# Attention loop of a Mamba and cross-attention kernel: tiles in pairs, denominators as a second TensorE product

## The chip, the cores and the metric

One core of a Trainium2 chip. The metric is the device time of one launch in microseconds; lower is better. Engines are called by the names of the profile: PE is TensorE (PEld its weight loads), DVE is VectorE, ACT is ScalarE, POOL is GpSimd, SP is SyncE, which issues the DMAs here.

## The reference

Two layers on x of shape (16, 512, 256). Layer 0 puts 64 projected context tokens in front of each sequence and runs four Mamba blocks over it (in-projection, short convolution, selective scan of 16 states on 512 channels, gate, out-projection, residual), and then an RMS norm. Layer 1 is a cross-attention of 16 heads of 16 channels onto the 64 context tokens, followed by an MLP:

```python
attn = jax.nn.softmax(jnp.einsum('bhqd,bhkd->bhqk', q, k) * scale, axis=-1)
o = jnp.einsum('bhqk,bhkd->bhqd', attn, v).transpose(0, 2, 1, 3).reshape(B, N1, C1)
x = x + (o @ Wproj + bproj)
h = jax.nn.gelu(layernorm(x, ln3_w, ln3_b) @ W1 + b1, approximate=False)
x = x + (h @ W2 + b2)
```

All data is fp32. Only the first two of these lines are touched by the change.

## The kernel before

The 16 sequences go in four blocks of four. A block runs 16 scan steps (four layers by four sequences), then the attention and the MLP of its four sequences; the scan stage of the next block begins inside the MLP. Each engine has its own instruction stream, written out by hand in its order, and semaphores are the only link between them. Counters carry the order: `av` counts DVE's attention steps, `asc` ScalarE's, `apl` GpSimd's, `adone` TensorE's attention jobs, and `aread[k]` the reads of PSUM bank k. A list of jobs fixes which job uses which of the eight banks and in which turn.

The attention of a block has eight units, one for each sequence b and each half m of 128 channels (eight heads). A unit has four tiles j of 32 channels, two heads each; a tile is 128 x 512, where the 512 columns are four groups of 128 queries by two heads by 64 keys. So a loop has 32 tiles.

- Ahead of the loop `masked` (on DVE, L1310) spreads the keys of a unit over a block-diagonal operand Kbd, one such pass per unit, two of them before the loop and six inside. L1321 does the same for the values (Vbd) with `v_mask`.
- TensorE, `scores` (L723): for two tiles at a time, eight products with 32 rows of the array each, into two of banks 0 to 3.
- DVE takes the maximum over the 64 keys (L1341, into `mx`) and subtracts it (L1345, into `prob`).
- ScalarE takes the exponential in place (`exponent`, L1095).
- DVE sums (L1332) and takes the reciprocal (L1335) in `normaliser`, one tile later.
- GpSimd multiplies the 512 columns by the reciprocals (`attend`, L1458).
- TensorE turns the tile (`turn`, L734: four transposes, banks 4 and 5), five tiles behind the scores (`TURN_LAG`). ScalarE evicts it into the ring `pT` of eight tiles (`turned`, in `from_bank`, L1033).
- TensorE multiplies by the values (`pv`, L745), six tiles behind: one product of 128 rows by 32 columns, into the 32 rows of the output that belong to the tile. After four of them ScalarE evicts the unit into `oT` (`product_out`, also L1033).

Between the tiles stand the last steps for the block's fourth sequence: `final(3)` (L1285), its mean, `centre` (L1294, L1298), variance (`root`, L1033 and L1038), `scaled` (L1305), and the queries of sequences 2 and 3 (`product`, L674, evicted by `query`). Behind the loop come the output projections (`proj`, L674), the norm and the MLP (`up` L674, `down` L806). SP loads the MLP's second weights once the last Kbd is built (L1587), and the next block's first weights after the query of sequence 3.

TensorE's order in the loop before, by slots x of one tile:

```python
for x in slots:
    if x % 2 == 0 and x < len(tiles):
        scores(x)
    ...
    if 0 <= x - TURN_LAG < len(tiles):
        turn(x - TURN_LAG)
    if x >= PV_LAG:
        pv(x - PV_LAG)
```

Of the kernel before, what the change touches and what calls it, by code (L numbers as in the profile page):

```python
# [5 lines left out]
ALU = mybir.AluOpType  # L6
ACT = mybir.ActivationFunctionType
AX = mybir.AxisListType

P = 128  # L10
# [85 lines left out]
TURN_LAG, PV_LAG = 5, 6  # L96
TILE_BANKS = {"score": (0, 1, 2, 3), "turn": (4, 5), "pv": (6, 7)}
# [107 lines left out]
def program(nc, xT, ctxT, w_early, ip_x, ip_z, xp_w, dt_w, op_w, a_log, d_par, pre_w1, pre_w2, cst,  # L205
            cst_attention, avec, wq, wk, wv, wp, w1, w2, b2, kept, c_rows, out):
    ctx = ExitStack()
    with ctx:
# [8 lines left out]
        csts = sb("csts", [P, 289])  # L217
# [4 lines left out]
        one_at_bias = csts[:, 288:289]  # L222
# [61 lines left out]
        mx = view(2, 8)  # L284
        den = view(2, 8)
        rden = view(2, 8)
# [28 lines left out]
        acst = view(424)  # L315
# [9 lines left out]
        head_mask, v_mask = acst[:, 384:392], acst[:, 392:424]  # L325
# [69 lines left out]
        ends = list(jobs)  # L395
        tiles = [(b, m, j) for b, m in units for j in range(4)]
        slots = range(len(tiles) + PV_LAG)
        extra = {5: [("mean", 3)], 9: [("q", 2, 0)], 11: [("q", 2, 1)], 14: [("var", 3)], 20: [("q", 3, 0)], 22: [("q", 3, 1)]}
        for x in slots:
            s = [("score", *t) for t in tiles[x:x + 2]] if x % 2 == 0 else []  # L400
            e = extra.get(x, [])
            t = [("turn", *tiles[x - TURN_LAG])] if 0 <= x - TURN_LAG < len(tiles) else []
            p = tiles[x - PV_LAG] if x >= PV_LAG else (None, None, None)
            jobs += s + e + t + ([("pv", *p[0:2])] if p[2] == 0 else [])
            ends += s + e + t + ([("pv", *p[0:2])] if p[2] == 3 else [])
# [5 lines left out]
        jobs, ends = jobs + last, ends + last  # L411
        ended = {j: i for i, j in enumerate(ends)}
        bank_of, turn_of, on_bank, turns = {}, {}, [0] * 8, {k: -1 for k in TILE_BANKS}
        for i, j in enumerate(jobs):
            if i < four or i >= eight:
                k = i % 4 if i < four else (i - eight) % 5
            elif j[0] != "proj" and j[0][-1] != "3":
                kind = j[0] if j[0] in TILE_BANKS else "turn"
                turns[kind] += 1
                k = TILE_BANKS[kind][turns[kind] % len(TILE_BANKS[kind])]  # L420
            else:
                k = (i - four) % 8
            bank_of[j], turn_of[j] = k, on_bank[k]
            on_bank[k] += 1
        adone = sem("attention_job_done")
        aread = [sem(f"attention_job_read{i}") for i in range(8)]

# [32 lines left out]
        def per_tile(i):  # L460
            return [f"max{i}"] + ([f"sum{i - 1}", f"rec{i - 1}"] if i else [])

        vector_order = ["ccen0", "csq0", "csq1", "cn0", "cn1", "kbd00", "kbd01"]
        for i in range(len(units)):
            for r in range(4):
                vector_order += per_tile(4 * i + r) + (["fin30", "fin31"] if 4 * i + r == 1 else [])
            vector_order += {0: ["cen3", "csq_3"], 3: ["xn30", "xn31"]}.get(i, [])
            if i + 2 < len(units):
                vector_order.append("kbd{}{}".format(*units[i + 2]))
        av = Steps(sem("attention_vector"), vector_order + ["sum31", "rec31"]  # L470
                   + ["den0", "dsq0", "den1", "dsq1", "den2", "dsq2", "yn00", "yn01", "den3", "dsq3"]
                   + [f"yn{b}{k}" for b in (1, 2, 3) for k in range(KD)])
        asc = Steps(sem("attention_scalar"),
                    ["crs", "cb0", "cb1", "cb0d", "cb1d", "sq3", "rs3"] + [f"e{i}" for i in range(15)] + ["rv3"]
                    + [f"e{i}" for i in range(15, 18)] + ["xb30", "xb31"] + [f"e{i}" for i in range(18, 32)]
# [3 lines left out]
        apl = Steps(sem("attention_pool"), [f"p{i}" for i in range(32)])  # L479
# [62 lines left out]
        def _(pe):  # L542
# [155 lines left out]
            def attention(bk, then):  # L698
# [15 lines left out]
                def scores(x):  # L714
                    b, m, j0 = tiles[x]
                    pe.wait_ge(av.sem, av.upto(bk, f"kbd{b}{m}"))
                    for j in (j0, j0 + 1):
                        await_reads(pe, bk, ("score", b, m, j), [("q", b, m)])
                    for r in range(4):
                        for j in (j0, j0 + 1):  # L720
                            rows = slice(32 * j, 32 * j + 32)
                            o = abank(("score", b, m, j))[:, r * P:(r + 1) * P].rearrange("p (a k) -> p a k", a=2)
                            i = nc.tensor.matmul(o, q[rows, b, m, r * P:(r + 1) * P],  # L723
                                                 Kbd[rows, KD * b + m, 2 * j:2 * j + 2, :], start=True, stop=True)
                            if r == 3:
                                i.then_inc(adone, 1)
# [11 lines left out]
                def pv(x):  # L738
                    b, m, j = tiles[x]
                    job = ("pv", b, m)  # L740
                    if j == 0:
# [5 lines left out]
                    if j == 3:  # L747
                        t.then_inc(adone, 1)
# [947 lines left out]
```

## Time and profile before

| | |
|---|---|
| median of 3 runs | 8749.79 us (8738.89 to 8761.13) |
| profiled execution: span from first to last instruction | 8758.3 us |
| mean granted TensorE clock | 0.943 of full |
| PE busy | 7541.7 us (86%) |
| DVE busy | 6915.6 us (79%) |
| POOL busy | 6082.7 us (69%) |
| ACT busy | 5521.0 us (63%) |

The span is the profiled execution's own time as the profile gives it; what lies around it is not shown. The shares are over the whole span, most of which is the scan stage. The attention loop is run four times, once per block, and has to be read from its own windows.

### The profile page before, as it was taken

Reading aid. Unit: us, or ns where it says so; the run is one execution under the profiler, and the core shown is the slowest. Engines: PE = TensorE matmul, PEld = TensorE weight load, DVE = VectorE, ACT = ScalarE, POOL = GpSimd, SP = SyncE. Lnnn points to the kernel's source line nnn. Section 1 sums busy time; section 2 is a strip of 40 time slices with the busy share of each in tenths; the row PEclk is TensorE's granted clock in tenths of the full one; section 3 lists DMA queues with packets and bytes.
Section 4 is the critical chain, followed back from the end, with each engine's and each line's share of the span. In section 5 each row is a group of like instructions: output and inputs, shape, how many; then the busy total and the mean of one; then the engine's idle time right before and its main releaser. Section 6 shows DMA issues by size and latency. Waiting matters only on the chain. (4 is left out here: it accounts for less than half of the span.)

```text
span 8758.3 us, 163471 instructions
## 1 busy us (share of the span) xinstructions
PE 7541.7 (86%) x67488; PEld 5200.9 (59%) x67488; DVE 6915.6 (79%) x6906; ACT 5521.0 (63%) x8491; POOL 6082.7 (69%) x3204
## 2 busy tenths in 40 slices
PE   7886788888888888888888888888889888888879
PEld 4664466666664666666654666666654666666655
DVE  5887788888875588888875688888874688888873
ACT  5665676666654566666653666666654666667643
POOL 5883488888871588888861588888861588888861
PEclk8997899999999999999999999999999999999989
DMA  1111111111100111111100111111100111111100
GB/s 62 51 51 63 41 46 43 46 43 51 56 28 25 55 46 43 46 48 56 48 32 20 53 46 43 46 52 56 43 32 22 52 46 43 53 55 46 43 32 15
DMA packets 133156, 388.71 MB, mean 44 GB/s; under 512 B 49580, under 2 KB 78188, under 8 KB 95552
## 3 DMA queue, kind: packets, MB, share of 16 engines
q1 hardware_dynamic: 132416, 378.25, 12.0%
q8 instruction: 537, 8.80, 0.4%
q14 instruction: 203, 1.66, 0.1%
HBM read 364.97 MB, written 13.24 MB: 43 GB/s over the span
## 5 line engine op out<-in xcount | busy, mean ns | idle before, releaser
L1167 DVE TENSOR_TENSOR_SCAN arena<-arena,ps 128x512 f32<-128x512 f32 x4608 | 5493.0, 1254 | 1019.2 <-issue 822.1
L1418 POOL TENSOR_TENSOR arena<-arena 128x1024 f32<-128x1024 f32 x2240 | 5262.7, 2363 | 1115.4 <-DVE arena L1167 1087.0
L863 ACT ACTIVATE arena<-arena,rate 128x512 f32<-128x512 f32 (+1 forms) x4608 | 3040.6, 713 | 583.8 <-DVE arena L1167 579.3
L572 PEld LDWEIGHTS ps<-csts,arena 128*128 128x128 f32 x17920 | 2115.6, 146 | 514.3 <-issue 423.0
L572 PE MATMUL ps<-csts,arena 128*128 128x128 f32 x17920 | 2354.8, 283 | 4.8 <-POOL arena L1418 4.7
L555 PE MATMUL ps<-arena 32*128 32x128 f32 x36864 | 1434.8, 295 | 919.5 <-DVE arena L1167 910.1
L555 PEld LDWEIGHTS ps<-arena 32*128 32x128 f32 x36864 | 1213.0, 196 | 1176.6 <-DVE arena L1167 591.5
L1439 POOL TENSOR_TENSOR arena<-arena 128x512 f32<-128x512 f32 x288 | 372.2, 1292 | 797.9 <-ACT arena L997 564.9
L608 PE MATMUL ps<-arena 128*128 128x512 f32 x1152 | 661.3, 705 | 36.1 <-DVE arena L1177 21.3
L613 PE MATMUL ps<-arena 128*128 128x512 f32 x1120 | 554.4, 618 | 60.6 <-ACT arena L1005 49.2
L904 ACT ACTIVATE arena<-ps 128x512 f32<-128x512 f32 x280 | 167.1, 597 | 673.4 <-PE ps L572 672.9
L648 PE MATMUL ps<-arena 128*128 128x512 f32 x1120 | 570.4, 616 | 0.0
L1197 DVE SCALAR_TENSOR_TENSOR ps<-arena,ps 128x512 f32<-128x512 f32 x576 | 426.5, 741 | 67.1 <-ACT ps L950 62.2
L608 PEld LDWEIGHTS ps<-arena 128*128 128x128 f32 x1152 | 245.6, 231 | 283.8 <-issue 217.6
L674 PE MATMUL ps<-arena 128*128 128x512 f32 (+2 forms) x896 | 385.3, 572 | 3.1 <-ACT arena L1033 3.1
L1458 POOL TENSOR_TENSOR arena<-arena 128x512 f32<-128x512 f32 x128 | 141.8, 1109 | 339.7 <-DVE arena L1335 339.7
L1384 DVE TENSOR_TENSOR arena<-ps,arena 128x256 f32<-128x256 f32 x64 | 27.2, 425 | 420.9 <-PE ps L806 404.6
L1005 ACT ACTIVATE arena<-ps 128x512 f32<-128x512 f32 x288 | 169.7, 589 | 274.1 <-PE ps L634 274.1
L613 PEld LDWEIGHTS ps<-arena 128*128 128x128 f32 x1120 | 194.7, 192 | 239.3 <-issue 142.9
L629 PE MATMUL ps<-arena 33*128 33x512 f32 x576 | 320.4, 659 | 0.0
L619 PE MATMUL ps<-arena 128*80 128x512 f32 x576 | 301.8, 631 | 8.9 <-ACT arena L957 4.9
L1427 POOL TENSOR_TENSOR arena<-csts,arena 128x512 f32<-128x512 f32 x288 | 301.6, 1049 | 0.0
(108 smaller groups left out, 6548.3 us busy)
## 6 DMA issues: line engine op xcount, KB each, us to landing
arena<-c_rows SPq DMA_DIRECT2D x288, 1024.0 KB, 4.6
arena<-ip_x SPq DMA_DIRECT2D x20, 512.0 KB, 3.9
arena<-ip_z SPq DMA_DIRECT2D x20, 512.0 KB, 4.0
arena<-op_w SPq DMA_DIRECT2D x20, 512.0 KB, 3.9
hT<-xT SPq DMA_DIRECT2D x16, 512.0 KB, 3.6
arena<-w SPq DMA_DIRECT2D x8, 1024.0 KB, 5.1
out<-arena SPq DMA_DIRECT2D x64, 128.0 KB, 1.7
arena<-xp_w SPq DMA_DIRECT2D x20, 160.0 KB, 2.5
```

Source lines behind the costliest of these rows:

```text
L555: i = nc.tensor.matmul(o, dtxT[rows, c, b, :], diagB[rows, quad, b, :].rearrange("p (i s) -> p i s", s=Q), start=True, stop=True)
L572: i = nc.tensor.matmul(acc[:, b * P:(b + 1) * P], hs[:, place(n, v) + s, b * P:(b + 1) * P], eye, start=False, stop=(v + 1) % CU == 0 and ...
L608: i = nc.tensor.matmul(o, ipx[:, k, c * P:(c + 1) * P], xn[:, k, :], start=k == 0, stop=k == KD - 1)
L613: i = nc.tensor.matmul(o, ipz[:, k, c * P:(c + 1) * P], xn[:, k, :], start=k == 0, stop=k == KD - 1)
L629: i = nc.tensor.matmul(o, dtw[0:DR + DS + 1, c * P:(c + 1) * P], xdbl[0:DR + DS + 1, :], start=True, stop=True)
L648: i = nc.tensor.matmul(o, opw[:, k, c * P:(c + 1) * P], zs[:, m % ZS, k, :], start=k == 0, stop=k == KI - 1)
L674: last = nc.tensor.matmul(o, lhs, rhs, start=i == 0, stop=i == len(parts) - 1)
L863: nc.scalar.activation(o, i, ACT.Exp, scale=rate[:, ph.layer(n), g:g + 1]).then_inc(decay.sem, 1)
L1167: nc.vector.tensor_tensor_scan(hs[:, place(n, v) + g % 2, :], dA[:, g % RING, :], quad[:, g % Q::Q], init[:, n % 2, g:g + 1] if ph.main() ...
L1197: i = nc.vector.scalar_tensor_tensor(o, w, taps[:, c, k:k + 1], acc_c, ALU.mult, ALU.add)
L1418: nc.gpsimd.tensor_tensor(hs[:, a:a + 2, :], hs[:, a:a + 2, :], Crep[:, 2 * pair:2 * pair + 2, :], ALU.mult).then_inc(prod.sem, 1)
L1439: nc.gpsimd.tensor_tensor(dtx, dt_of(m, c), xs[:, m % 2, c, :], ALU.mult).then_inc(dtx_ready.sem, 1)
```

## The change

The loop goes by pairs of tiles, and one DVE or ScalarE instruction handles both tiles of a pair: maximum, subtraction and exponential have 1024 columns, over two banks of PSUM in the first two cases. The scores of a pair lie in banks 0 and 1 or 2 and 3, and a counter of its own (`scores_read`) tells that DVE has read them. The sum, the reciprocal and GpSimd's product on the tiles are gone: tiles are turned and multiplied unnormalised. TensorE gets a second product per tile, `v_mask` by the same turned tile, into bank 7; it leaves each head's denominator on all 16 rows of that head. ScalarE takes the logarithm of that bank into `rden` and then the exponential of its negative, and GpSimd multiplies `oT` of the unit by `rden`. The turn has one bank (4), queries, mean and variance share bank 5, the weighted product has bank 6. GpSimd builds all eight Kbd ahead of its loop instead of DVE. `v_mask` moves to the constants that stay loaded. The turn lies two slots (pairs) behind the scores, a unit's products four slots behind its first scores.

```diff
-TURN_LAG, PV_LAG = 5, 6
-TILE_BANKS = {"score": (0, 1, 2, 3), "turn": (4, 5), "pv": (6, 7)}
+TURN_LAG, UNIT_LAG = 2, 4
+TILE_BANK = {"turn": 4, "q": 5, "mean": 5, "var": 5, "pv": 6, "den": 7}
+EXTRA = {1: ("q", 2, 0), 2: ("mean", 3), 3: ("q", 2, 1), 5: ("var", 3), 9: ("q", 3, 0), 11: ("q", 3, 1)}
...
+        pairs = tiles[::2]
+        slots = range(len(pairs) + UNIT_LAG)
+        unit_at = {2 * u + UNIT_LAG: u for u in range(len(units))}
...
                 def scores(x):
-                    b, m, j0 = tiles[x]
-                    pe.wait_ge(av.sem, av.upto(bk, f"kbd{b}{m}"))
-                    for j in (j0, j0 + 1):
-                        await_reads(pe, bk, ("score", b, m, j), [("q", b, m)])
+                    b, m, j0 = pairs[x]
+                    pe.wait_ge(apl.sem, apl.upto(bk, f"kbd{b}{m}"))
+                    await_read(pe, bk, ("q", b, m))
+                    if x < 2:
+                        for k in (2 * x, 2 * x + 1):
+                            pe.wait_ge(aread[k], bk * on_bank[k] + (taken[k] + 1))
+                    else:
+                        pe.wait_ge(scores_read, bk * len(pairs) + (x - 1))
...
-                def turn(x):
-                    b, m, j = tiles[x]
+                def turn(t):
+                    b, m, j = tiles[t]
                     job = ("turn", b, m, j)
-                    pe.wait_ge(apl.sem, apl.upto(bk, f"p{x}"))
+                    pe.wait_ge(asc.sem, asc.upto(bk, f"e{t // 2}"))
...
+                def weighed(u):
+                    b, m = units[u]
+                    await_reads(pe, bk, ("pv", b, m), [("v", b), ("turn", b, m, 3)])
+                    for j in range(4):
+                        t = nc.tensor.matmul(abank(("pv", b, m))[32 * j:32 * j + 32, :], Vbd[:, b, m * 4 + j, :],
+                                             pT[:, (4 * u + j) % 8, :], start=True, stop=True)
+                    t.then_inc(adone, 1)
+                    await_bank(pe, bk, ("den", b, m))
+                    for j in range(4):
+                        t = nc.tensor.matmul(abank(("den", b, m))[32 * j:32 * j + 32, :], v_mask,
+                                             pT[:, (4 * u + j) % 8, :], start=True, stop=True)
+                    t.then_inc(adone, 1)
 
                 for x in slots:
-                    if x % 2 == 0 and x < len(tiles):
+                    if x < len(pairs):
                         scores(x)
-                    for e in extra.get(x, []):
+                    if 0 <= x - TURN_LAG < len(pairs):
+                        turn(2 * (x - TURN_LAG))
+                    if x in EXTRA:
+                        e = EXTRA[x]
...
-                    if 0 <= x - TURN_LAG < len(tiles):
-                        turn(x - TURN_LAG)
-                    if x >= PV_LAG:
-                        pv(x - PV_LAG)
+                    if x in unit_at:
+                        weighed(unit_at[x])
+                    if 0 <= x - TURN_LAG < len(pairs):
+                        turn(2 * (x - TURN_LAG) + 1)
...
+                for x in range(len(pairs) + UNIT_LAG + 1):
+                    if x - 1 in unit_at:
+                        u = unit_at[x - 1]
+                        b, m = units[u]
+                        from_bank(bk, ("pv", b, m), oT[:, b, m, :], ACT.Copy)
+                        if u > 1:
+                            act.wait_ge(apl.sem, apl.upto(bk, "o{}{}".format(*units[u - 2])))
+                        from_bank(bk, ("den", b, m), rden[:, u % 2, :], ACT.Ln)
+                    if x - 1 in EXTRA and EXTRA[x - 1][0] == "q":
+                        query(bk, *EXTRA[x - 1][1:])
...
+                    if 0 <= x - TURN_LAG < len(pairs):
+                        turned(2 * (x - TURN_LAG))
+                    if x < len(pairs):
                         exponent(x)
...
+                    if x - 1 in unit_at:
+                        await_read(act, bk, ("den", *units[u]))
+                        nc.scalar.activation(rden[:, u % 2, :], rden[:, u % 2, :], ACT.Exp, scale=-1.0
+                                             ).then_inc(asc.sem, 1)
+                    if 0 <= x - TURN_LAG < len(pairs):
+                        turned(2 * (x - TURN_LAG) + 1)
...
+                for x, (b, m, r) in enumerate(pairs):
+                    k = 2 * (x % 2)
+                    s = ps[:, k:k + 2, :].rearrange("p r (a k) -> p (r a) k", a=8)
+                    await_job(dve, bk, ("score", b, m, r))
+                    nc.vector.tensor_reduce(mx[:, x % 2, :], s, AX.X, ALU.max).then_inc(av.sem, 1)
...
+                for b, m in units:
+                    await_read(pool, bk, ("k", m))
+                    nc.gpsimd.tensor_tensor(Kbd[:, KD * b + m, :, :],
+                                            kT[:, m, b * LC:(b + 1) * LC].unsqueeze(1).broadcast_to([P, 8, LC]),
+                                            head_mask.unsqueeze(2).broadcast_to([P, 8, LC]), ALU.mult
+                                            ).then_inc(apl.sem, 1)
+                for u, (b, m) in enumerate(units):
+                    pool.wait_ge(asc.sem, asc.upto(bk, f"rd{u}"))
+                    nc.gpsimd.tensor_tensor(oT[:, b, m, :], oT[:, b, m, :], rden[:, u % 2, :], ALU.mult
+                                            ).then_inc(apl.sem, 1)
...
-                sp.wait_ge(av.sem, av.upto(bk, "kbd31"))
+                for b in R4:
+                    await_read(sp, bk, ("v", b))
+                    sp.sem_inc(passed, 1)
+                sp.wait_ge(apl.sem, apl.upto(bk, "kbd31"))
```

## Rows read from the trace of the kernel before

**Rows 1.** Windows, one for each attention loop; the header names the columns.

```profile
core 0: us, PE busy (x) PEld busy (x) DVE busy (x) ACT busy (x) POOL busy (x), PEclk, DMA share, GB/s
2637.75:2737.07 99.32, 83.76 (x474) 39.88 (x473) 77.07 (x141) 44.95 (x80) 35.45 (x32) 0.91 0.09 29
4596.70:4697.73 101.03, 85.48 (x473) 40.66 (x472) 77.08 (x141) 45.17 (x80) 35.45 (x32) 0.90 0.09 29
6557.62:6656.31 98.69, 83.82 (x474) 39.88 (x473) 77.07 (x141) 45.05 (x80) 35.44 (x32) 0.91 0.09 30
8512.10:8611.41 99.31, 83.74 (x473) 39.88 (x472) 77.08 (x141) 45.05 (x80) 35.44 (x32) 0.91 0.04 11
```

**Rows 2.** Groups of DVE's instructions in the first loop: busy us, mean ns, idle before.

```profile
L1345 DVE TENSOR_TENSOR arena<-ps,arena 128x512 f32<-128x512 f32 x32 | 22.1, 692 | 3.1 <-DVE arena L1341 0.5
L1332 DVE TENSOR_REDUCE arena<-arena 128x8 f32<-128x512 f32 x32 | 21.6, 676 | 0.0
L1341 DVE TENSOR_REDUCE arena<-ps 128x8 f32<-128x512 f32 x32 | 21.2, 664 | 15.2 <-PE ps L723 15.2
L1335 DVE RECIPROCAL arena<-arena 128x8 f32<-128x8 f32 x32 | 6.5, 203 | 1.1
L1310 DVE TENSOR_TENSOR arena<-arena 128x512 f32<-128x512 f32 x6 | 3.9, 654 | 0.0
...
L1298 DVE TENSOR_TENSOR arena<-arena 128x1024 f32<-128x1024 f32 x1 | 1.2, 1226 | 0.1
```

**Rows 3.** Timeline of DVE, first loop: start us, us, engine, line, [idle before].

```profile
2642.43 2.15 DVE L1285 SCALAR_TENSOR_TENSOR hT<-hT,avecs,arena 128x512 f32<-128x512 f32 x2
...
2714.44 0.69 DVE L1341 TENSOR_REDUCE arena<-ps 128x8 f32<-128x512 f32 x1 [0.35 <-PE ps L723]
...
2719.30 0.69 DVE L1341 TENSOR_REDUCE arena<-ps 128x8 f32<-128x512 f32 x1 [0.36 <-PE ps L723]
```

**Rows 4.** Timeline of PE, first loop; products of fp32 count two passes.

```profile
2637.75 1.72 PE L723 MATMUL ps<-arena 32*128 32x128 f32 x32
...
2667.76 1.16 PE L723 MATMUL ps<-arena 32*128 32x128 f32 x16
...
2722.96 1.16 PE L723 MATMUL ps<-arena 32*128 32x128 f32 x16
...
2733.71 1.05 PE L745 MATMUL ps<-arena 128*32 128x512 f32 x2
2734.69 0.66 PE L734 MATMUL ps<-csts,arena 128*128 128x128 f32 x4
2735.27 1.86 PE L745 MATMUL ps<-arena 128*32 128x512 f32 x4
2737.07 7.13 PE L674 MATMUL ps<-arena 128*128 128x512 f32 x16
```

**Rows 5.** Timeline of ACT, first loop.

```profile
2682.43 1.08 ACT L1033 ACTIVATE arena<-ps 128x512 f32<-128x512 f32 x2 [0.27 <-PE ps L734]
2683.54 0.63 ACT L1038 ACTIVATE arena<-arena 128x512 f32<-128x512 f32 x1
...
2735.44 0.60 ACT L1033 ACTIVATE arena<-ps 128x512 f32<-128x512 f32 x1 [0.97 <-PE ps L734]
```

**Rows 6.** Groups of ACT's instructions, whole run.

```profile
L916 ACT ACTIVATE arena<-hT 128x1024 f32<-128x1024 f32 x72 | 75.7, 1051 | 16.6 <-DVE hT L1207 16.5
```

**Rows 7.** Timeline of POOL around the start of the first loop.

```profile
2642.59 1.44 POOL L1458 TENSOR_TENSOR arena<-arena 128x512 f32<-128x512 f32 x1 [31.91 <-DVE arena L1335]
```

**Rows 8.** Timeline of PEld (weight loads) at the end of the first loop.

```profile
2736.09 0.14 PEld L745 LDWEIGHTS ps<-arena 128*32 128x32 f32 x2 [0.68 <-ACT arena L1033]
```

**Rows 9.** Timeline of PE in the scan stage.

```profile
2602.16 1.17 PE L555 MATMUL ps<-arena 32*128 32x128 f32 x32
2603.27 1.09 PE L572 MATMUL ps<-csts,arena 128*128 128x128 f32 x8
```

**Rows 10.** Windows, columns as in the first group: a loop's start, a scan stretch.

```profile
2638.00:2660.00 22.00, 12.97 (x83) 7.52 (x82) 20.48 (x35) 6.20 (x11) 6.65 (x6) 0.66 0.00 0
...
2300.00:2400.00 100.00, 86.79 (x886) 62.08 (x880) 89.16 (x85) 70.95 (x109) 83.05 (x41) 0.98 0.12 44
```

More of the change, by code:

```diff
@@ L394, in program @@
         jobs += [("ms", 3), ("q", 1, 0), ("q", 1, 1)]
-        ends = list(jobs)
+        ahead_of_loop = len(jobs)
         tiles = [(b, m, j) for b, m in units for j in range(4)]
-        slots = range(len(tiles) + PV_LAG)
-        extra = {5: [("mean", 3)], 9: [("q", 2, 0)], 11: [("q", 2, 1)], 14: [("var", 3)], 20: [("q", 3, 0)], 22: [("q", 3, 1)]}
+        pairs = tiles[::2]
+        slots = range(len(pairs) + UNIT_LAG)
+        unit_at = {2 * u + UNIT_LAG: u for u in range(len(units))}
         for x in slots:
[L400 to L405, printed above, removed]
+            t = tiles[2 * (x - TURN_LAG):2 * (x - TURN_LAG) + 2] if x >= TURN_LAG else []
+            jobs += [("score", *pairs[x])] if x < len(pairs) else []
+            jobs += [("turn", *t[0])] if t else []
+            jobs += [EXTRA[x]] if x in EXTRA else []
+            jobs += [("pv", *units[unit_at[x]]), ("den", *units[unit_at[x]])] if x in unit_at else []
+            jobs += [("turn", *t[1])] if t else []
+        loop_ends = len(jobs)
         last = [("proj", 0, 0), ("proj", 0, 1), ("proj", 1, 0), ("proj", 1, 1), ("mean3", 0), ("proj", 2, 0), ("proj", 2, 1),
@@ L410, in program @@
         last += MLP_ORDER
-        jobs, ends = jobs + last, ends + last
-        ended = {j: i for i, j in enumerate(ends)}
-        bank_of, turn_of, on_bank, turns = {}, {}, [0] * 8, {k: -1 for k in TILE_BANKS}
+        jobs += last
+        ended = {j: i for i, j in enumerate(jobs)}
+        bank_of, turn_of, on_bank = {}, {}, [0] * 8
         for i, j in enumerate(jobs):
+            if j[0] == "score":
+                continue
             if i < four or i >= eight:
                 k = i % 4 if i < four else (i - eight) % 5
[L417 to L420, printed above, removed]
+            elif i < ahead_of_loop:
+                k = 4 + i - four
+            elif i < loop_ends:
+                k = TILE_BANK[j[0]]
             else:
-                k = (i - four) % 8
+                k = (i - loop_ends) % 8
             bank_of[j], turn_of[j] = k, on_bank[k]
             on_bank[k] += 1
+        taken = [sum(bank_of[j] == k for j in jobs[:four]) for k in range(4)]
         adone = sem("attention_job_done")
         aread = [sem(f"attention_job_read{i}") for i in range(8)]
+        scores_read = sem("scores_read")
         def abank(j):
@@ L1103, in product_out, with turned @@
-                def product_out(x):
-                    b, m, j = tiles[x]
-                    from_bank(bk, ("pv", b, m), oT[:, b, m, :], ACT.Copy)
-                for x in slots:
-                    if x == 15:
+                    b, m, j = pairs[x]
+                    act.wait_ge(scores_read, bk * len(pairs) + (x + 1))
+                    nc.scalar.activation(prob[:, m, j:j + 2, :], prob[:, m, j:j + 2, :], ACT.Exp).then_inc(asc.sem, 1)
+                def turned(t):
+                    b, m, j = tiles[t]
+                    if t >= 8:
+                        await_job(act, bk, ("den", *units[t // 4 - 2]))
+                    from_bank(bk, ("turn", b, m, j), pT[:, t % 8, :], ACT.Copy)
@@ new lines, in attend @@
+                for x in range(len(pairs) + UNIT_LAG + 1):
+                    if x - 1 in unit_at:
[7 more added lines that the diff above has]
+                        query(bk, *EXTRA[x - 1][1:])
+                    if x == 6:
```

137 lines of the change are left out of this document (37 added, 100 removed).

## Prediction

> **What bounds the kernel now.** I read the four attention loops first, since the diff touches nothing else that runs long. Cut from the first score product to the first output projection, they take 99.3, 101.0, 98.7 and 99.3 us, 398.3 us in all [rows 1]. The table of DVE's lines says what fills them: DVE is busy 77 of 99 us, and per tile it runs four operations, maximum, subtraction, sum and reciprocal, 0.66 + 0.69 + 0.68 + 0.20 us [rows 2]. TensorE counts 84 us, ScalarE only 45, GpSimd 35 [rows 1].
>
> The timeline of DVE shows how they interlock. In the second half a pair of tiles returns every 4.86 us (2714.44, 2719.30), of which DVE idles 0.36 for the scores [rows 3]. Before that come the passes for the block's fourth sequence: `final` alone holds DVE 2.15 us [rows 3]. So one loop splits into three stretches, by the starts of the scores on TensorE: 30.0 us until those of the sixth pair (2637.75 to 2667.76), 55.2 us for ten more pairs (to 2722.96), and a tail of 14.1 us to the projection at 2737.07 [rows 4]. In that tail the last pair goes through DVE, ScalarE, DVE again, GpSimd, turn, eviction and the weighted product.
>
> **What the change removes.** Per loop DVE loses 32 sums and 32 reciprocals (21.6 + 6.5 us) and six head masks (L1310, 3.9 us); its maxima and subtractions go from 64 instructions to 32 of double size. A two-operand pass of 1024 elements costs 1.23 us where 512 cost 0.65 [rows 2]: about 0.57 per 512 more. I take 0.66 + 0.56 = 1.22 for the maximum and 0.69 + 0.56 = 1.25 for the subtraction; above, they cannot cost more than two small ones, 1.33 and 1.38; below, twice the 0.57 with no fixed cost, 1.14 each. DVE needs about 2.5 us per pair instead of 4.5. GpSimd's 32 normalising passes (35.4 us) become eight masks and eight products.
>
> **What it adds.** ScalarE: the exponential of 1024 elements, 1.05 us by the square of that size [rows 6] (at most two of 0.63, 1.26), still two evictions per pair of 0.6 [rows 5], and per unit of four tiles a logarithm and an exponential of some 0.6 each. Logarithm and exponential already follow each other in this loop with no table load between (2682.43, 2683.54) [rows 5], so none is charged. ScalarE then has roughly 3 us per pair and is no bound. The masks on GpSimd cost 1.0 to 1.4 us each, as the products there do (the first 1.44, the mean 35.45 / 32 = 1.1) [rows 1, 7]; GpSimd sat idle 31.9 us before the first [rows 7], and the scores wait for TensorE's projections until 2637.75 anyway [rows 4]. If that cover went, the first mask would cost at most its 1.4 us. SP now also waits on the V reads and on GpSimd's last mask instead of DVE's; the w2 load behind that wait goes out earlier, as the masks now all run ahead of the loop, and the layer loads behind it keep their own wait on the last query. I cost these moves at nothing.
>
> TensorE gets the large item: four denominator products per unit beside the four weighted ones, and all eight are now issued together, W, between the two turns of a slot. A pass over 512 columns takes 0.43 us (the projection's 16 passes from 2737.07 take 7.13, of which 0.2 is the end of the last) [rows 4], and each product has two passes. One after another, eight products are 16 x 0.43 = 6.9 us. But each writes only 32 columns of the array. Two rows bear on whether such column strips overlap. At the end of the loop two weighted products of neighbouring strips follow each other: the second loads its weights at 2736.09 [rows 8], while the first, begun at 2735.27 [rows 4], streams till 2735.27 + 0.03 + 0.86 = 2736.16. Queued, it would end 0.06 later; it ends at 2737.13, which is 2736.09 + 1.05, the time of one alone [rows 4]. A small overlap of about 0.06 us, but real. And the row strips of the scan stage overlap almost fully: 32 passes of 128 columns, 0.107 us each and 3.4 us in a row, take 1.11 us to the next product [rows 9]. I take W as four passes of 0.43 per strip plus the 0.24 that the scan row shows over its ideal 0.86: **1.95 us**, between 1.95 and 6.95.
>
> The Trainium skill, "TensorEngine Tiling (Array Packing)", section Tiling Modes, says that tiles operate independently, loading weights and multiplying in parallel. Its page "TensorE: Matmul & The Clock Gate", Part 3, gives 2.38 times for three column tiles; as an estimate from this page of the skill W would be 6.9 / 2.38 = 2.9 us and the total some 8725 us. The trace before shows only the 0.06 us.
>
> **The new period.** The turn has one bank now, so turn and eviction alternate, and ScalarE puts an exponential between the two evictions of a slot. Followed round, with hops of 0.05 us, two slots (one unit) close on this chain: scores to DVE 1.24, maximum 1.27, subtraction 1.30, exponential 0.96, the unit's small exponential 0.55, second eviction 0.63, turn 0.585 (2734.69 to 2735.27), W 1.95, turn 0.585 = **9.07 us** [rows 2, 4, 5], against 9.72 before. The steady part gains little; it is a chain of latencies, and no engine is full.
>
> *Start*, to the sixth pair's scores: scores 1.24, pair 0 on DVE 2.5, `final` 2.0, pair 1 2.5, exponential 1.0, the query's eviction 0.6 (it shares bank 5 with the mean), mean 1.85, centring and square 2.5, pair 3 2.5, exponential 1.0, eviction 0.65, turn 0.6, W 1.95, turn 0.6 = 21.5. Before it was 30.0. The clock: in 2638 to 2660 it was 0.66 of full [rows 10], so two thirds of that time stood at the lower level, 1.2 GHz; TensorE's 6.2 us of this chain then cost 0.68 x 6.2 = 4.2 more. I keep that loss. *Middle*: 5 x 9.07 = 45.4 (before 55.2). *Tail*: scores, maximum, subtraction, exponential, small exponential and eviction 5.95, turn and W 2.5, three more turns of 1.4 each with their evictions (0.75 from a turn to its eviction at 2735.44 [rows 4, 5], 0.6 and a hop), and the last W 1.95, together 14.7 (before 14.1). The last scaling on GpSimd hides behind the projections of sequences 0 to 2.
>
> Sum: 21.5 + 4.2 + 45.4 + 14.7 = 85.8 us a loop, 343.2 in four; 398.3 - 343.2 = 55.1 us saved. After the loop TensorE runs the same work from its own queue, so the saving stays. The span of the profiled execution, 8758.3 us, is 8.5 above the median of the three runs, within their scatter; taken from the median: 8749.8 - 55.1 = **8695 us**.
>
> **Rivals.** (1) *Column strips queue.* Then W is 6.95 us, the unit's chain 14.07, and a loop 81.6 + 8 x 5.0 = 121.6; four make 88 us more, 8838 us. For it: the overlap seen is 0.06 us on one kind of pair, and DVE's 28 us of sums and reciprocals would be paid by 8 x 3.4 = 28 us more on an engine that already counts 84 of 99. Against it: those 0.06 us, and the row strips [rows 8, 9]. Each microsecond in W costs 8 x 4 = 32; the sign turns at W = 1.95 + 55.1 / 32 = 3.7 us. Chance 0.11.
>
> (2) *Partial overlap*, W near 2.9 to 3.7: 30 to 55 us of the gain go, 8725 to 8750. Chance 0.09.
>
> (3) *The clock falls through the loop.* TensorE now waits inside every slot; at half clock TensorE's 4.3 us of the unit's chain (1.24 + 0.585 + 1.95 + 0.585) grow by that much, which puts a loop at 81.6 + 8 x 4.36 = 116.5 us and the total 67.7 above the median, 8817. Against it: the scan stage, full of turns with gaps of their own, is granted 0.98 at 87% busy [rows 10]. Chance 0.03.
>
> (4) *The change does less than it says* where the start stays on the same waits (centring for the fourth sequence, then its query) and only the 9.07 against 9.72 is earned: 8 x 0.65 x 4 = 21 us, 8729. Against it, the start's chain above. Chance 0.05.
>
> **How the numbers follow.** The forecast keeps 0.72. Its own range: no clock loss and 1.14 us passes, loop 80, 8672, less 11 us of scatter below the median, **8661**; above, the small passes at their upper bounds cost 4 us a loop, 8711. The range reaches through rivals 2 and 4 to **8750** and leaves (1) and (3) out, 0.14, and the little below it. About 0.3% (26 us) is what a measurement of this kernel tells from no change: faster by more needs 8723 or less. That is the forecast and the near edge of rivals 2 and 4, 0.02: 0.74; the rest of those two is no change: 0.12; slower, rivals 1 and 3: 0.14.
>
> **What would show it.** In the profile after: score groups of TensorE 9 us apart per unit; W 1.9 to 2.2 us, eight products with equal starts by strips; DVE 45 us busy per loop; loops of 80 to 90 us; no table load in the loop. Wrong if W takes 6.9 us, if the granted clock of the loop is below 0.9, or if passes over two banks cost more than two small ones.

## The result and the profile after

The changed kernel takes 8697.67 us (median of 4 runs, 8695.26 to 8707.04) where the kernel before took 8744.34 (4 runs, 8730.24 to 8761.13): a ratio of 0.9954, with a 95% interval of 0.9937 to 0.9971, so some 47 us less. The profiled execution took 8697.11 us, its span 8695.3.

The windows of the four loops, cut as those of before, from the first score product to the first output projection (columns in the header):

```profile
core 0: us, PE busy (x) PEld busy (x) DVE busy (x) ACT busy (x) POOL busy (x), PEclk, DMA share, GB/s
2634.75:2720.85 86.10, 68.05 (x537) 39.51 (x537) 44.08 (x39) 50.63 (x79) 8.88 (x7) 0.90 0.10 31
4573.22:4663.92 90.70, 72.80 (x538) 40.42 (x537) 44.05 (x39) 50.61 (x79) 8.88 (x7) 0.84 0.09 30
6522.67:6612.36 89.69, 70.87 (x538) 39.05 (x537) 44.08 (x39) 50.63 (x79) 8.89 (x7) 0.87 0.10 30
8457.59:8548.28 90.69, 72.79 (x537) 40.41 (x536) 44.06 (x39) 50.62 (x79) 8.88 (x7) 0.84 0.03 10
```

The loops together fall from 398.3 us [rows 1] to 357.2, by 41.1. DVE, which filled 77 us of a loop, now fills 44; no engine is full any more. TensorE's granted clock has gone down, from 0.90 or 0.91 to 0.84 to 0.90.

DVE's groups in the first loop (busy us, mean ns of one, then the idle time before them and what ended it):

```profile
L1342 DVE TENSOR_TENSOR arena<-ps,arena 128x1024 f32<-128x1024 f32 x16 | 19.6, 1225 | 1.4
L1338 DVE TENSOR_REDUCE arena<-ps 128x16 f32<-128x1024 f32 x16 | 19.6, 1223 | 29.7 <-PE ps L730 29.7
L1303 DVE SCALAR_TENSOR_TENSOR hT<-hT,avecs,arena 128x512 f32<-128x512 f32 x2 | 1.4, 744 | 0.0
```

Sums, reciprocals and masks are gone. In their place stands idle time: DVE waits 29.7 us in this loop for scores, where it waited 15.2 [rows 2]. The loop has become a chain of latencies that goes round TensorE, DVE and ScalarE.

TensorE's timeline in the same loop (start us, us; L730 are the scores, L741 the turns, L749 the weighted products, L754 the denominators):

```profile
2655.01 1.06 PE L749 MATMUL ps<-arena 128*32 128x512 f32 x8
2655.89 1.04 PE L754 MATMUL ps<-arena,csts 128*32 128x512 f32 x8
2656.87 0.65 PE L741 MATMUL ps<-csts,arena 128*128 128x128 f32 x4
2657.45 1.16 PE L730 MATMUL ps<-arena 32*128 32x128 f32 x16
...
2677.62 1.16 PE L730 MATMUL ps<-arena 32*128 32x128 f32 x16
...
2683.62 0.63 PE L741 MATMUL ps<-csts,arena 128*128 128x128 f32 x4 [1.01 <-ACT arena L1045]
...
2686.62 1.16 PE L730 MATMUL ps<-arena 32*128 32x128 f32 x16
```

The eight products W begin at 2655.01 and the next turn at 2656.87: W takes **1.86 us**. At full clock the scores of a unit come 9.00 us apart (2677.62, 2686.62). In every unit TensorE stands idle until ScalarE has evicted a turned tile: the 1.01 us at 2683.62.

The clock by stretches of the first loop and of the second (the columns as above):

```profile
2642.00:2650.00 8.00, 6.13 (x26) 3.52 (x27) 4.68 (x6) 3.68 (x5) 0.00 (x0) 0.57 0.00 0
2650.00:2657.45 7.45, 6.67 (x52) 3.56 (x50) 5.15 (x5) 4.28 (x6) 0.00 (x0) 1.00 0.01 3
2657.45:2669.50 12.05, 9.74 (x89) 6.15 (x88) 7.96 (x8) 9.78 (x17) 1.27 (x1) 1.00 0.00 0
2669.50:2676.00 6.50, 5.96 (x36) 3.80 (x40) 3.17 (x3) 3.28 (x6) 1.26 (x1) 0.50 0.01 3
2676.00:2700.00 24.00, 21.07 (x192) 12.73 (x182) 12.29 (x11) 16.33 (x26) 2.54 (x2) 0.99 0.25 76
...
4638.00:4648.00 10.00, 7.92 (x54) 3.76 (x51) 3.38 (x3) 5.46 (x9) 1.27 (x1) 0.66 0.00 0
4648.00:4664.00 16.00, 10.25 (x53) 3.54 (x53) 1.52 (x2) 6.74 (x12) 2.53 (x2) 0.75 0.01 1
```

Before, the lower level lay at the start [rows 10]. Now it comes back in the middle (0.50, which is 1.2 GHz, in 2669.5 to 2676) and in the tail. The slow stretches begin at a wait of TensorE or right behind one: 1.84 us ahead of the turn at 2670.04, which is the first work in the slow stretch, as the timeline shows; the scores and W there take close to double.

```profile
2670.04 1.09 PE L741 MATMUL ps<-csts,arena 128*128 128x128 f32 x4 [1.84 <-ACT arena L1045]
2671.05 2.08 PE L730 MATMUL ps<-arena 32*128 32x128 f32 x16
2673.06 1.11 PE L741 MATMUL ps<-csts,arena 128*128 128x128 f32 x4
2674.11 1.94 PE L749 MATMUL ps<-arena 128*32 128x512 f32 x8
2675.81 1.29 PE L754 MATMUL ps<-arena,csts 128*32 128x512 f32 x8
...
2701.62 0.63 PE L741 MATMUL ps<-csts,arena 128*128 128x128 f32 x4 [1.70 <-ACT arena L1045]
...
4640.23 1.09 PE L741 MATMUL ps<-csts,arena 128*128 128x128 f32 x4 [1.70 <-ACT arena L1045]
```

That unit lasts from 2666.45 to 2677.62, 11.17 us instead of 9.00. The length of a wait alone does not decide it: behind the same 1.70 us of waiting the turn takes 0.63 us in the first loop (2701.62) and 1.09 in the second (4640.23).

One thing the loops don't explain: the spans differ by 63.0 us, the loops by 41.1. The other 22 lie in the scan stages and what stands around them, where the diff changes nothing. Already the first loop starts 3 us earlier (2634.75 against 2637.75). Over the kernels below the time outside the loops, span less the four windows, runs from 8310 to 8360 us: before 8360, after 8338, and the other eight 8310 to 8351, in no order that follows an edit. It goes with TensorE's clock there. The ten kernels have thirty stretches between two loops, of 1842 to 1860 us. Those with a granted clock of 0.95 take 1853.7 to 1859.9 us, those with 0.96 or 0.97 take 1842.2 to 1853.2, and DVE is busy 1479 to 1481 us in all of them. The profiled execution of before is the slowest of its four runs. The medians less the loops run from 8324 to 8350 us, so two totals tell kernels apart only to some 25 us. The loops, read from their windows in one execution of each kernel, are what tells the edits apart.

### The profile page after: what moved, and what is told of

Its sections match the earlier page's. It is cut to its first block and busy times, and to the rows that moved or that the text cites. A ratio compares the mean times of both kernels' runs of the same rounds, so it can differ in the third digit from the quotient of the medians.

```text
span 8695.3 us, 163303 instructions
## 1 busy us (share of the span) xinstructions
PE 7468.1 (86%) x67744; PEld 5182.2 (60%) x67744; DVE 6777.0 (78%) x6490; ACT 5545.6 (64%) x8491; POOL 6013.7 (69%) x3140
## 5 line engine op out<-in xcount | busy, mean ns | idle before, releaser
L1431 POOL TENSOR_TENSOR arena<-arena 128x512 f32<-128x512 f32 x288 | 371.7, 1291 | 767.9 <-ACT arena L1009 533.4
L616 PE MATMUL ps<-arena 128*128 128x512 f32 x1120 | 555.6, 619 | 60.9 <-ACT arena L1017 49.3
L916 ACT ACTIVATE arena<-ps 128x512 f32<-128x512 f32 x280 | 167.1, 597 | 660.3 <-PE ps L575 656.4
L1017 ACT ACTIVATE arena<-ps 128x512 f32<-128x512 f32 x288 | 169.6, 589 | 268.7 <-PE ps L637 268.7
L969 ACT ACTIVATE arena<-ps 128x512 f32<-128x512 f32 x280 | 165.2, 590 | 203.9 <-PE ps L616 203.6
```

The costliest lines, as they stand in the source:

```text
L616: i = nc.tensor.matmul(o, ipz[:, k, c * P:(c + 1) * P], xn[:, k, :], start=k == 0, stop=k == KD - 1)
L1431: nc.gpsimd.tensor_tensor(dtx, dt_of(m, c), xs[:, m % 2, c, :], ALU.mult).then_inc(dtx_ready.sem, 1)
```

## The experiments

All are edits of the changed kernel but one (the masks alone), which is an edit of the kernel before. Each loop is given in the order of the run; "clock" is the granted clock of the loop. A ratio is taken to the kernel before as it ran beside the kernel of the row: a median of 8744.3 us for the change, 8749.4 for the denominators, eviction first and the filler, and 8744.0 for the masks and the two banks.

| kernel | loops, us | sum | clock | median us | ratio to before |
|---|---|---|---|---|---|
| before | 99.3, 101.0, 98.7, 99.3 | 398.3 | 0.90 to 0.91 | 8744.3 | |
| after | 86.1, 90.7, 89.7, 90.7 | 357.2 | 0.84 to 0.90 | 8697.7 | 0.9954 [0.9937, 0.9971] |
| denominators twice | 99.2, 99.2, 99.2, 95.1 | 392.8 | 0.85 to 0.89 | 8716.7 | 0.9961 [0.9949, 0.9973] |
| denominators on the whole array | 113.0, 112.4, 112.4, 112.9 | 450.7 | 0.86 | 8785.9 | 1.0037 [1.0023, 1.0051] |
| strip by strip | 90.9, 90.9, 90.3, 86.3 | 358.4 | 0.84 to 0.90 | 8697.5 (one run) | |
| eviction first | 83.1, 86.7, 83.2, 83.4 | 336.4 | 0.84 to 0.88 | 8660.6 | 0.99 [0.9883, 0.9918] |
| filler products | 82.4, 85.6, 85.5, 85.4 | 338.8 | 0.94 to 0.98 | 8678.2 | 0.9915 [0.9899, 0.993] |
| masks alone (edit of before) | 97.6, 97.0, 96.9, 100.0 | 391.5 | 0.90 to 0.93 | 8741.6 | 0.9997 [0.9987, 1.0007] |
| two banks | 76.9, 77.0, 76.7, 76.7 | 307.4 | 0.96 | 8652.7 | 0.9889 [0.9874, 0.9904] |
| two banks and filler | 75.8 in all four | 303.2 | 1.00 | 8637.2 | 0.9872 [0.9857, 0.9887] |

### Do the column strips overlap, and does W lie on the path?

**Denominators twice.** Each denominator product is issued a second time, to the same place.

```diff
-                    for j in range(4):
+                    for j in 2 * list(range(4)):
                         t = nc.tensor.matmul(abank(("den", b, m))[32 * j:32 * j + 32, :], v_mask,
```

> The four denominator products of a unit are issued twice. Theory (W lies on the chain with its whole length): W grows by two passes, 0.86 us, each loop by about 7 us, the total by about 28 us. Rival (TensorE has idle time in every slot that takes the products up): loops grow by under 2 us, the total by under 8 us.

TensorE's timeline of this run:

```profile
2674.32 1.16 PE L730 MATMUL ps<-arena 32*128 32x128 f32 x16
...
2680.88 1.07 PE L749 MATMUL ps<-arena 128*32 128x512 f32 x8
2681.76 1.90 PE L754 MATMUL ps<-arena,csts 128*32 128x512 f32 x16
2683.59 0.66 PE L741 MATMUL ps<-csts,arena 128*128 128x128 f32 x4
2684.18 1.16 PE L730 MATMUL ps<-arena 32*128 32x128 f32 x16
```

W is 2.71 us (2680.88 to 2683.59), 0.85 more for four products more, which is two passes of 0.43 and not eight. The unit grows by the same, from 9.00 to 9.86 (2674.32 to 2684.18). So W lies on the path with its whole length. The loops grow by 35.6 us: 8 x 0.85 x 4 = 27 of it is W itself. Of the other 8 some 7 lie behind the last unit of the middle, in the tails: three of them take 22.1 us at a granted clock of 0.70, where the changed kernel's take 16.2 to 18.1 at 0.78 to 0.89. The medians of the totals are only 19 us apart, where 28 were expected; in the profiled executions this kernel has 8316 us outside the loops where the changed one has 8338.

**Denominators on the whole array.** The stationary operand is widened to 128 columns, with `v_mask` in the 32 columns of tile j and zeros elsewhere, and the four products accumulate into one bank. The numbers computed are the same; the column strips are gone.

```diff
-                        t = nc.tensor.matmul(abank(("den", b, m))[32 * j:32 * j + 32, :], v_mask,
-                                             pT[:, (4 * u + j) % 8, :], start=True, stop=True)
+                        t = nc.tensor.matmul(abank(("den", b, m)), v_full[:, j, :],
+                                             pT[:, (4 * u + j) % 8, :], start=j == 0, stop=j == 3)
...
```

> The denominators are built by four products over all 128 columns of the array, accumulated in the same bank, in place of four products of 32 columns each; the output is the same. Theory (the 32-column strips run at the same time, the whole array can't): the denominators take 8 passes of 0.43 us in a row, W grows from 1.86 to about 4.4 us, each loop by about 20 us, the total by about 80 us, to some 35 us above the kernel before. Rival (strips queue too): no change, within 10 us.

TensorE's timeline of this run (L750 weighted, L755 denominators, L742 the turn):

```profile
2656.08 1.07 PE L750 MATMUL ps<-arena 128*32 128x512 f32 x8
2657.07 3.70 PE L755 MATMUL ps<-arena,csts 128*128 128x512 f32 x8
2660.61 0.60 PE L742 MATMUL ps<-csts,arena 128*128 128x128 f32 x4
```

The same four denominators take 3.70 us where the strips took 1.04, and W becomes 4.53 us. The loops grow by 93.5 us, and the kernel is slower than before. The edit also lets the four products add up in one bank, but that is not needed for the difference: products of 128 columns that go into one bank after another, the projections, take 0.43 us a pass as well [rows 4], and 8 x 0.43 is 3.4. The sign of the whole change therefore hangs on the strips. By the prediction's 32 us per microsecond of W, 2.67 us more would be 85.

**Strip by strip.** Each strip's weighted product is followed at once by the denominator of the same strip; both signals come at the end.

```diff
-                    for j in range(4):
-                        t = nc.tensor.matmul(abank(("pv", b, m))[32 * j:32 * j + 32, :], Vbd[:, b, m * 4 + j, :],
-                                             pT[:, (4 * u + j) % 8, :], start=True, stop=True)
-                    t.then_inc(adone, 1)
                     await_bank(pe, bk, ("den", b, m))
                     for j in range(4):
+                        i = nc.tensor.matmul(abank(("pv", b, m))[32 * j:32 * j + 32, :], Vbd[:, b, m * 4 + j, :],
+                                             pT[:, (4 * u + j) % 8, :], start=True, stop=True)
                         t = nc.tensor.matmul(abank(("den", b, m))[32 * j:32 * j + 32, :], v_mask,
                                              pT[:, (4 * u + j) % 8, :], start=True, stop=True)
+                    i.then_inc(adone, 1)
```

> The eight products of a unit in another order: strip by strip, the weighted one and the denominator of a strip behind each other, in place of four weighted and then four denominators. Theory (each strip works off its own products, whatever stands between them in the program): W stays at 1.9 us and the loops at 86 to 91. Rival (a strip only starts in the program's order, so neighbours must be on different strips): three strips wait for the one before, W grows to 4 us or more and each loop by 15 us or more.

TensorE's timeline of this run:

```profile
2646.65 1.09 PE L750 MATMUL ps<-arena 128*32 128x512 f32 x8
2647.53 1.06 PE L752 MATMUL ps<-arena,csts 128*32 128x512 f32 x8
2648.52 0.66 PE L741 MATMUL ps<-csts,arena 128*128 128x128 f32 x4
```

W is 1.87 us, as with the two groups one after the other. Although the second product of the program now belongs to the first strip again, the records still stand as eight weighted passes and then eight denominators, as if each strip worked off its own products and none held up the next. The order in the program decides nothing here; whether TensorE itself or the building of the program puts the passes side by side, the trace does not tell.

### What closes the unit's chain?

**Eviction first.** On ScalarE the second eviction of a slot goes ahead of the exponential.

```diff
                     if 0 <= x - TURN_LAG < len(pairs):
                         turned(2 * (x - TURN_LAG))
+                        turned(2 * (x - TURN_LAG) + 1)
                     if x < len(pairs):
                         exponent(x)
...
-                    if 0 <= x - TURN_LAG < len(pairs):
-                        turned(2 * (x - TURN_LAG) + 1)
```

> Both evictions of a pair go ahead of the pair's exponential in ScalarE's order. Theory (the two-slot chain scores, maximum, subtraction, exponential, eviction, turn, products, turn sets the period, because the second eviction and so the one turn bank stand behind the exponential): the turn no longer waits for an exponential, the unit's period falls from 9.0 to about 8.3 us at full clock, the loop by about 5 us, the total by about 20 us. Rival (the period is set by how much TensorE has to do or by its clock): loops stay at 86 to 91 us, the total within 5 us.

What the edit removes can be read from ScalarE's timeline of the changed kernel (L1107 the exponential, L1045 evictions, L1135 the small exponential of a unit):

```profile
2681.41 1.06 ACT L1107 ACTIVATE arena<-arena 128x1024 f32<-128x1024 f32 x1 [1.36 <-DVE arena L1342]
2682.38 0.61 ACT L1135 ACTIVATE arena<-arena 128x512 f32<-128x512 f32 x1
2682.90 1.06 ACT L1045 ACTIVATE arena<-ps 128x512 f32<-128x512 f32 x2
```

ScalarE waits 1.36 us for DVE's subtraction, then runs the exponential, then the small one, and only then evicts the second turned tile. TensorE needs that eviction for the next turn (the 1.01 us at 2683.62 above), and W stands behind that turn. With the eviction moved ahead the score groups of a unit stand 8.0 us apart at full clock (8.34 in the unit with the variance):

```profile
2668.06 1.16 PE L730 MATMUL ps<-arena 32*128 32x128 f32 x16
...
2676.05 1.16 PE L730 MATMUL ps<-arena 32*128 32x128 f32 x16
...
2684.05 1.16 PE L730 MATMUL ps<-arena 32*128 32x128 f32 x16
```

The loops fall by 20.8 us, 3.0 to 7.3 each. So the prediction's chain through the exponential is the one that closed the unit, and it is not a necessary one. The medians fall by 37 us; the part that the loops don't have lies outside them and is within the scatter told above.

**Two banks.** Eviction first, and the turns alternate between banks 4 and 5; the queries, means and variances go to bank 6.

```diff
-TILE_BANK = {"turn": 4, "q": 5, "mean": 5, "var": 5, "pv": 6, "den": 7}
+TILE_BANK = {"turn": 4, "q": 6, "mean": 6, "var": 6, "pv": 6, "den": 7}
...
-                k = TILE_BANK[j[0]]
+                k = 4 + j[3] % 2 if j[0] == "turn" else TILE_BANK[j[0]]
...
```

> Both evictions ahead of the exponential, and the turn alternates between two banks (4 and 5; queries, mean and variance share bank 6 with the weighted product). Theory (what is left of the period is the turn bank's round trip through ScalarE): the second turn starts without the first eviction, the unit's period falls by another 1.3 us at full clock, the loop by 5 to 6 us below the 84 us of evictions first alone, the total by about 20 us. Rival (ScalarE or the clock sets the pace by now): loops stay at 82 to 87 us.

TensorE's timeline of this run, two units, the second with a query:

```profile
2672.30 1.16 PE L730 MATMUL ps<-arena 32*128 32x128 f32 x16
2673.39 1.09 PE L741 MATMUL ps<-csts,arena 128*128 128x128 f32 x8
...
2679.83 1.16 PE L730 MATMUL ps<-arena 32*128 32x128 f32 x16
...
2682.17 1.95 PE L677 MATMUL ps<-arena 128*128 128x512 f32 x4 [0.59 <-ACT arena L1045]
...
2687.26 1.07 PE L749 MATMUL ps<-arena 128*32 128x512 f32 x8 [1.02 <-ACT arena L1045]
...
2689.70 1.16 PE L730 MATMUL ps<-arena 32*128 32x128 f32 x16
```

In the first of these units two turns (eight transposes) follow each other without the eviction between, and it takes 7.53 us (2672.30 to 2679.83). The second takes 9.87: queries and the weighted product now share bank 6, and TensorE waits 0.59 us ahead of the query and 1.02 ahead of W. So the units part. The five of the first loop's middle take 9.75, 7.53, 9.87, 9.87 and 6.31 us here and 8.34, 12.33, 7.99, 8.00 and 11.18 with eviction first. The three with the variance or a query grow by 1.4 to 1.9 us. The other two fall by 4.8 and 4.9, where eviction first had granted clocks of 0.72 and 0.69, so that part of their fall is the clock and not the bank.

The tail, at a granted clock of 1.00 in both runs' first loops, falls from 13.47 us to 11.03. There the one bank for the turns was the second half of the chain; how much of the fall of the units without a query is the bank's, the runs don't tell apart. What the queries now lose in bank 6 stands against it. In sum the loops fall to 76.7 to 77.0 us, another 29 us in four against eviction first, a little more than expected, but the expected 1.3 us per unit did not come unit by unit. The medians of the totals differ by only 8 us, where 20 were expected; this run has 8351 us outside the loops and eviction first 8310.

### Is the missing time the clock?

**Filler products.** TensorE runs products that nobody reads, into the denominators' bank while it is free: three in the third slot, and one in each slot that has a W from the second unit on. The output is untouched; it is ten products, or twenty passes, more per loop (x557 against x537 in the windows).

```diff
                     if x < len(pairs):
                         scores(x)
+                    if unit_at.get(x, 0) > 0:
+                        await_read(pe, bk, ("den", *units[unit_at[x] - 1]))
+                        nc.tensor.matmul(ps[:, 7, :], ones_x, X[0][0], start=True, stop=True)
...
```

> TensorE gets products whose result nobody reads, in bank 7, where it waits: three in the wait ahead of the mean, one ahead of the first turn of each slot with W from the second on. Theory (the loop's excess over 81 us is TensorE's lower clock after its waits): the granted clock of the loops rises from 0.84 to 0.90 to above 0.95 and the loops fall to 81 to 84 us, the total by 20 to 30 us. Rival (the excess is in the chain of waits, whatever the clock): the clock rises or not, the loops stay or grow by up to 6 us, the total up to 24 us slower.

The windows of the first two loops of this run:

```profile
2628.68:2711.07 82.39, 71.99 (x557) 40.36 (x556) 44.08 (x39) 50.43 (x79) 8.90 (x7) 0.98 0.11 33
4556.70:4642.27 85.57, 75.17 (x557) 41.59 (x556) 44.08 (x39) 50.42 (x79) 8.90 (x7) 0.94 0.10 32
```

More work on TensorE makes every loop shorter, by 3.7 to 5.3 us, and the granted clock of the loops goes up to 0.94 to 0.98. DVE, ScalarE and GpSimd do what they did, in the same busy time. The prediction's sum without clock loss is 81.6 us a loop; the four loops stood 30.8 us above it, and the filler takes 18.3 of that away. So most of the excess is the clock. Less than was expected: a clock above 0.95 and at most 84 us a loop came in one loop of four.

**Two banks and filler.** Both edits together.

> As the run with two turn banks, and with the products that nobody reads in TensorE's waits. Theory (the clock's loss stays there, TensorE still waits): the granted clock of the loops rises above 0.93 and they fall by 3 to 5 us each to 73 to 76 us. Rival (TensorE now has no wait that the filler fits in, each adds its 0.86 us): loops grow by up to 6 us.

```profile
2634.65:2710.46 75.81, 70.43 (x558) 39.96 (x557) 43.89 (x39) 48.83 (x79) 8.97 (x7) 1.00 0.12 36
```

With a granted clock of 1.00 every loop takes 75.81 us. Over the two banks alone that is 1 us a loop and not the 3 to 5 expected, since a loop with two banks is already granted 0.96. At 8637.15 us (8626.51 to 8642.93), 1.3% below the kernel before, this is the fastest of the kernels measured. Its filler computes nothing.

### The part that cost nothing

**Masks alone.** In the kernel before, GpSimd builds all eight Kbd ahead of the loop and DVE none; nothing else is changed.

```diff
-        vector_order = ["ccen0", "csq0", "csq1", "cn0", "cn1", "kbd00", "kbd01"]
+        vector_order = ["ccen0", "csq0", "csq1", "cn0", "cn1"]
...
-                    if r == 3 and i // 4 + 2 < len(units):
-                        masked(*units[i // 4 + 2])
...
+                for b, m in units:
+                    await_read(pool, bk, ("k", m))
+                    nc.gpsimd.tensor_tensor(Kbd[:, KD * b + m, :, :],
...
```

> The kernel before, with one part of the change alone: GpSimd builds the eight masked key operands ahead of its loop, DVE none. Theory (before, DVE was the engine that set the loop): six masks of 0.65 us leave DVE in each loop, 3.9 us; about half of its idle time before the scores stays, so the loops get 2 to 4 us shorter, the total 8 to 16 us. Rival (GpSimd's masks collide with DVE's and the loop waits on other things): loops the same within 1 us.

```profile
2626.77:2724.38 97.61, 83.04 (x474) 39.25 (x473) 73.73 (x135) 45.09 (x80) 34.10 (x32) 0.93 0.09 28
```

DVE's busy time falls by 3.3 us in the loop (77.07 to 73.73), the loops by 6.9 us in four, 1.7 on average (the second by 4.0, while the fourth grows by 0.7), and the total by nothing that can be told. Below what was expected: in the kernel before DVE also waited for scores (its idle time at L1330, the maximum of this kernel, is 17.1 us in this loop against 15.2 [rows 2]), and part of the freed time turned into that wait. In the changed kernel the masks run ahead of the loop, as predicted:

```profile
2624.30 8.04 POOL L1449 TENSOR_TENSOR arena<-arena 128x512 f32<-128x512 f32 x8 [16.62 <-ACT arena L1045]
```

They end at 2632.3, 2.4 us before the first scores, at a mean of 1.0 us each.

## Why the prediction came out right, and which term did not

- **Direction and size**: 8695 us with 8661 to 8750 was forecast, 8697.67 was measured.
- **W**: 1.95 us forecast, 1.86 measured. The strips overlap almost fully; the 0.06 us of overlap in the trace before was a bad guide to the size, and the row strips of the scan stage [rows 9] a good one. The row itself says why: the second product waited 0.68 us for ScalarE's eviction [rows 8], so it could not have begun earlier, and the 0.06 us were all the overlap that was left to it. The Trainium skill, "TensorE: Matmul & The Clock Gate", Part 3, led to an estimate of 2.9 us by its figure for three column tiles; four here give 6.9 / 1.86 = 3.7 times. The Trainium skill, "TensorEngine Tiling (Array Packing)", section Tiling Modes, says that tiles work independently; the strip-by-strip run agrees, with 1.87 us. Rivals 1 and 2 fall. The whole-array run shows what lay behind rival 1: 4.53 us of W, and slower than before. That is beyond the 3.7 us from which the prediction had the sign turn.
- **The unit's chain**: 9.07 us forecast, 9.00 measured, and of the links that the prediction named. Eviction first took about 1 us out of the chain by changing ScalarE's order alone, and doubling the denominators put its 0.85 us in.
- **DVE's double passes**: 1.22 and 1.25 us forecast, 1.223 and 1.225 measured. **The exponential**: 1.05 forecast, 1.057 measured.
- **Masks at nothing**: the masks end before the first scores. There is no table load in the loop. What SP's waits cost was not measured apart.
- **The start**: 25.7 us forecast, 22.7 measured in each of the four loops (2634.75 to 2657.45). In two loops of the filler run, where the block's mean runs at the full clock, the same stretch takes 20.91 us. So the loss there is 1.8 us and not 4.2, and the sum without it, 21.5, was 0.6 too long; that is about what `final` took less than its 2.0 (1.4, the third line of DVE's groups above). In the first loop the lower level holds only in 2642 to 2650, where it held through most of 2638 to 2660 before [rows 10].
- **The middle and the tail**: here the prediction failed. It had 45.4 and 14.7 us, at the full clock. The first loop has 47.2 and 16.2, the second 49.9 (4595.92 to 4645.86) and 18.1, the third 49.3 and 17.7, the fourth 49.9 and 18.1, because one or two units run at the lower level (10.6 to 11.6 us instead of 9.0) and the tail does too. Per loop that is 0.3 us more to 4.9 us more than 85.8, in all 14 us: 357.2 against 343.2.

The step that was mis-sized is thus the clock: "I keep that loss", 4.2 us a loop, all at the start. At full clock a loop would take 80.6 us: 20.9 for the start, five units of 9.0, and 14.7 for the tail, as the filler run has it in three loops. Against that the loss is 5.5 to 10.1 us, 1.8 of it in the start and the rest in the middle and the tail. Rival 3 named this mechanism and priced its extreme, 117 us a loop with every unit slow; the truth is a quarter of the way. The argument that dismissed it was weak: the scan stage is granted 0.98 in 2300 to 2400, while TensorE counts 87% busy [rows 10], but only 0.93 in the 100 us ahead of that, at 89% busy. The changed loop has TensorE at 79 to 80% with waits of up to 3.5 us, and the start of the old loop, at 0.66, was the nearer row. The prediction's own sign for this, a granted clock of the loop below 0.9, came in three loops of four.

That the total came within 3 us all the same is partly luck. The forecast saved 55 from 8749.8; the loops saved 41, and the medians differ by 47 from a before of 8744.3. The 14 us by which the loops missed were offset by 5 us of a lower base and 6 us outside the loops, both within the scatter of the runs.

The time outside the loops scatters with the clock that TensorE is granted there (above); why that differs from one execution to the next was not settled.

## What to carry to other kernels

Products that each write 32 columns of TensorE's array ran four abreast, whatever their order in the program, so a second product on the same moving data (here the softmax denominators) cost 0.85 us per four tiles, while the same sums on the whole array turned the gain into a loss. When such a change takes the full engine off the bound, follow the chain of latencies that is left: here one line moved in ScalarE's order and one more bank for the turns were worth 50 us in the four loops, where the change itself was worth 41. Part of that is the clock, which was 0.96 with two banks against 0.84 to 0.88, and a bank freed for one job must be paid by another: the units with a query grew. And price TensorE's waits twice, once as waits and once as the clock that they cost: look at the granted clock of each stretch, not of the loop.

## What was not expected of the hardware

- Products that nobody reads made the loops 3.7 to 5.3 us shorter: the granted clock rose from 0.84 to 0.90 up to 0.94 to 0.98.
- Four whole-array products of 128 x 128 x 512 took 3.70 us, four of 32 columns 1.04 us: with the same data streamed, the wide ones take 3.6 times as long. They also accumulate into one bank, but the projections, which go from bank to bank, take the same 0.43 us a pass [rows 4].
- DVE's two `final` passes for the last sequence fell from 2.15 us [rows 3] to 1.4, with the same code. Before, they are unequal (of all eight in the run: shortest, median and longest in ns, then the first and the last start):

```profile
L1285 DVE SCALAR_TENSOR_TENSOR hT<-hT,avecs,arena x8: 699/1115/1533, 2642.4 to 8517.4; 128x512 f32<-128x512 f32 x8
```

The first pass begins at 2642.43 and takes 0.70 us. GpSimd's normalising pass begins at 2642.59 [rows 7], and the second `final` begins inside that pass, at 2643.04, and takes 1.53. It is so throughout: the kernel before has 48 such passes (L1285 and L1305, operands in SBUF alone), and the 8 that begin while a pass of GpSimd is under way take 1.53 us, the other 40 take 0.70 to 0.75. In the kernel after none of the 48 meets a pass of GpSimd, and all take 0.74 to 0.75. The masks-alone run, in which GpSimd still normalises, has the same 8 at 1.53. So the cost goes with whether GpSimd is at work when the pass begins; why, the traces do not show.
